# A gated MLP and a two-of-eight mixture of experts: loops written out, the next group's rating between the outputs, all biases as one product

## Chip, cores, metric

One core of one Trainium2 chip. The metric is the device time of a whole execution in microseconds, the slowest (here the only) core. Lower is better.

## What is computed

The input is 64 x 92 tokens of 64 features (`B` = 64, `T` = 92, `D` = 64) after a first stage. Nine residual stages follow, each behind a layer norm; the change touches two of them. All arithmetic is 32-bit float.

```python
def _L2_ffn_ref(x, W1, b1, Wg, bg, Wd, bd):          # C = 64, HID = 256, E = 8
    H = jax.nn.gelu(xf @ W1 + b1, approximate=False)
    probs = jax.nn.softmax((H @ Wg + bg) / TEMP, axis=-1)
    assign = jnp.argmax(probs, axis=-1)
    for e in range(Wd.shape[0]):
        y = H @ Wd[e] + bd[e]
        out = out + jnp.where((assign == e)[:, None], probs[:, e:e + 1] * y, 0.0)

def _L3_ffn_ref(x, Wg, bg, W1, b1, W2, b2):          # TOP_K = 2, E = 8
    gate_logits = xf @ Wg + bg
    top_w, top_i = jax.lax.top_k(gate_logits, TOP_K)
    top_w = jax.nn.softmax(top_w, axis=-1)
    w_dense = jnp.sum(jax.nn.one_hot(top_i, E) * top_w[..., None], axis=1)
    for e in range(E):
        h = jax.nn.gelu(xf @ W1[e] + b1[e], approximate=False)
        out = out + w_dense[:, e:e + 1] * (h @ W2[e] + b2[e])
```

So a bias row of an expert enters a token's result times the share of that expert: the sum over experts of share times bias is a product of the tokens-by-8 shares with the 8-by-64 biases.

## The kernel before

`program` runs stage after stage, with a barrier between them; tokens stand in the 92 partitions, the 64 batch rows side by side in `m.h` (residual) and `m.xn` (normed). Both stages work on groups of `G` = 4 batch rows, `NG` = 16 groups, each group's 4 x 92 tokens as the `GT` = 368 columns of one product. Each engine has its own program in a stage; they meet in semaphores. There is no scheduler: the order of the work is the order of the lines. `Chain` (L55) makes each VectorE step wait for the one before it; with `gap=True` an increment of a further semaphore stands in the queue behind it. Each engine runs a hardware loop (`Fori`) of eight turns with two groups in a body.

A 32-bit product is executed in two passes, and the trace records each pass as one MATMUL with its LDWEIGHTS; a turn (transpose) is one pass.

`Turned` (L1190 ff.) brings a group's tokens into columns: GpSimd copies them to `staged` (L1219), since the loop's address is not a constant, TensorE turns them by the identity (L1228), ScalarE copies them from PSUM to `xT` (L1236), below which one row of ones stands.

`gated_ffn` (L2044), per group: two hidden products of 368 columns (L2102), Gelu (L2134), the rating of four batch rows by 2 x 8-column products and one with a row of ones and the bias (L2111, L2112), softmax and argmax on VectorE (L2153 to L2167, the exponential on ScalarE at L2137), four output products with all eight experts side by side, 512 columns, again with one more for the bias (L2119, L2120), the chosen share times the output (L2170), the sum over experts (L2173), and the addition into `h` (L2175). The next group's turn waits on TensorE behind all of this, and `g`, the result of Gelu, has one buffer.

`top2_experts` (L2179), per group: turn, rating (L2259; the bias lies in the row below `xT`), then for each of eight experts the hidden products (L2236, one expert ahead), Gelu (L2284) and the outputs of four batch rows, each two products of 64 columns and one for the bias (L2246, L2247); VectorE chooses (L2300 to L2318), multiplies each expert's output with the share (L2323) and adds (L2327), at the end into `h` (L2329).

ScalarE's functions lie in sets of tables: Gelu and Exp each need a load (ACT_TABLE_LOAD), Copy is served by the set that is there, except at the head of a loop.

Of the kernel before, what the change touches and what calls it, by code (L numbers as in the profile page):

```python
# [15 lines left out]
T = 92  # L16
D = 64
# [2026 lines left out]
def gated_ffn(nc, m, c):  # L2044

    with Layer(nc) as ctx:
# [3 lines left out]
        bg = ctx.enter_context(nc.sbuf_tensor("gate_bg_sb", [ROWS_PE, E2], F32))  # L2050
        wd = ctx.enter_context(nc.sbuf_tensor("gate_wd_sb", [128, 2 * E2 * D], F32))
        bd = ctx.enter_context(nc.sbuf_tensor("gate_bd_sb", [ROWS_PE, E2 * D], F32))
        count = ctx.enter_context(nc.sbuf_tensor("gate_count_sb", [T, E2], F32))
        g = ctx.enter_context(nc.sbuf_tensor("gate_g", [128, 2, GT], F32))
# [7 lines left out]
        chosen = ctx.enter_context(nc.sbuf_tensor("gate_chosen", [T, G, E2], F32))  # L2062
        prod = ctx.enter_context(nc.sbuf_tensor("gate_prod", [T, 2, E2 * D], F32))
        y = ctx.enter_context(nc.sbuf_tensor("gate_y", [T, G * D], F32))
        weights = ctx.enter_context(nc.semaphore("gate_weights"))
        hidden_ready = ctx.enter_context(nc.semaphore("gate_hidden_ready"))
        act_ready = ctx.enter_context(nc.semaphore("gate_act_ready"))
        rated = ctx.enter_context(nc.semaphore("gate_rated"))
        centre_ready = ctx.enter_context(nc.semaphore("gate_centre_ready"))
        exp_ready = ctx.enter_context(nc.semaphore("gate_exp_ready"))  # L2070
        y_ready = ctx.enter_context(nc.semaphore("gate_y_ready"))
        y_read = ctx.enter_context(nc.semaphore("gate_y_read"))
        dve_gap = ctx.enter_context(nc.semaphore("gate_dve_gap"))
        steps = ctx.enter_context(nc.semaphore("gate_steps"))
        t = Turned(nc, m, ctx, "gate")
        block = ctx.block()
        ps = m.ps

        @block.sync
        def _(sp):  # L2080
            for to, name in ((w1, "gate_w1"), (b1, "gate_b1"), (wg, "gate_wg"), (bg, "gate_bg"), (wd, "gate_wd"), (bd, "gate_bd")):
                sp.dma_start(to[:, :], c[name]).then_inc(weights, 16)
            sp.dma_start(count[:, :], c["count"][:, 0:E2].broadcast_to([T, E2])).then_inc(weights, 16)

        @block.gpsimd
        def _(pool):
            t.credits(pool)
            with pool.Fori(0, NG // 2) as i:
                for u in range(2):
                    t.copy_in(pool, i * 2 + u, u)  # L2090

        @block.tensor
        def _(pe):
            pe.wait_ge(weights, 112)
            pe.wait_ge(t.ones_set, 2)
            with pe.Fori(0, NG // 2) as i:
                for u in range(2):
                    n = i * 2 + u
                    t.turn(pe, n, u)
                    pe.wait_ge(act_ready, n + 1)  # L2100
                    for k in range(2):
                        ins = nc.tensor.matmul(ps[:, 512 * (1 + k):512 * (1 + k) + GT], w1[:, k * 128:(k + 1) * 128], t.xT[:, u, :], start=True, stop=True)  # L2102
                    ins.then_inc(hidden_ready, 1)
                    pe.wait_ge(act_ready, n + 2)
                    pe.sem_inc(t.x_used, 1)

                    pe.wait_ge(centre_ready, n + 1)
                    for q in range(G):
                        out = ps[0:T, 1536 + q * E2:1536 + (q + 1) * E2]
                        for k in range(2):  # L2110
                            nc.tensor.matmul(out, g[:, k, q * T:(q + 1) * T], wg[:, k * E2:(k + 1) * E2], start=(k == 0), stop=False)  # L2111
                        ins = nc.tensor.matmul(out, m.ones[:, 0:T], bg[:, :], start=False, stop=True)  # L2112
                    ins.then_inc(rated, 1)
                    for q in range(G):

                        pe.wait_ge(y_read, n * G + q + 1)
                        out = ps[0:T, 2048 + 512 * q:2048 + 512 * (q + 1)]
                        for k in range(2):
                            nc.tensor.matmul(out, g[:, k, q * T:(q + 1) * T], wd[:, k * E2 * D:(k + 1) * E2 * D], start=(k == 0), stop=False)  # L2119
                        nc.tensor.matmul(out, m.ones[:, 0:T], bd[:, :], start=False, stop=True).then_inc(y_ready, 1)  # L2120

        @block.scalar
        def _(act):
            act.sem_inc(act_ready, 1)
            act.wait_ge(weights, 112)
            with act.Fori(0, NG // 2) as i:
                for u in range(2):
                    n = i * 2 + u
                    t.take_out(act, n, u)
                    act.wait_ge(hidden_ready, n + 1)  # L2130

                    act.wait_ge(y_ready, n * G + 1)
                    for k in range(2):
                        ins = nc.scalar.activation(g[:, k, :], ps[:, 512 * (1 + k):512 * (1 + k) + GT], ACT.Gelu, bias=b1[:, k:k + 1])  # L2134
                    ins.then_inc(act_ready, 1)
                    act.wait_ge(centre_ready, n + 2)
                    nc.scalar.activation(exps[:, :, :], centre[:, :, :], ACT.Exp).then_inc(exp_ready, 1)  # L2137

        @block.vector
        def _(dve):  # L2140
            step = Chain(dve, steps, dve_gap)
            dve.sem_inc(centre_ready, 1)
            dve.sem_inc(y_ready, 1)
            dve.sem_inc(y_read, G)
# [983 lines left out]
```

## Time and profile before

| | us |
|---|---|
| median of 3 runs (8554.78 to 8573.15) | 8557.95 |
| the profiled execution's own time | 8563.27 |
| its span, first to last instruction | 8561.5 |
| its mean granted TensorE clock | 0.802 |
| gated stage, first turn to last addition | 359.1 |
| experts stage, first turn to last operation | 488.4 |

The page gives busy time by engine (TensorE 6460.9 us, VectorE 4752.5, ScalarE 2851.9 over the whole span), the granted clock in tenths of 2.4 GHz for forty slices, and the queues. In a view by stretches each row is start:end, length, then busy time and count of PE (TensorE), PEld (its weight loads), DVE (VectorE), ACT (ScalarE) and POOL (GpSimd), the granted clock, the share of DMA and its rate. In order of time a row is start, duration, engine, line, operation, result <- operands, how many were merged, and in brackets the idle time of the engine just before it with the engine that ended it.

### The profile page before, as it was taken

To read this page: it belongs to the slowest core of one execution; us is meant where nothing else is said; L and a number is where in the kernel's file an instruction comes from. 1 tells how busy PE (TensorE), PEld (TensorE's weight loads), DVE (VectorE), ACT (ScalarE), POOL (GpSimd) and SP (SyncE) were. 2 spreads that over 40 slices of the span, in tenths; PEclk is the share of its full clock that TensorE was granted. 3 is DMA by queue.
4 is the path that set the end of the run, shared out by engine and by line. 5 is a ranking of instruction groups with operands and counts; after the bars stand their busy time and mean duration, and the time that the engine had idled before them with its cause. 6 is when DMAs were issued, how large, how long until landed. Compare 5 with 4: busy or idle time off the path is not lost. (4 is left out here: it accounts for less than half of the span.)

```text
span 8561.5 us, 210993 instructions
## 1 busy us (share of the span) xinstructions
PE 6460.9 (75%) x90890; PEld 4549.1 (53%) x90890; DVE 4752.5 (56%) x10307; ACT 2851.9 (33%) x5019; POOL 97.4 (1%) x193
## 2 busy tenths in 40 slices
PE   4977776765788852376768588888888888888798
PEld 3346665655688841253224255555555555555576
DVE  4862323228887826415874566666666666666432
ACT  2433332320000020004652144444444444444333
POOL 0000000000000000000000000000000000000000
PEclk9975555557898955566667799999999999999899
DMA  1221111111110001000000000000000000000000
GB/s 32 94 71 38 41 44 34 41 34 58 39 31 16 12 4 46 18 0 1 1 5 0 7 2 2 2 2 2 2 2 2 2 2 2 2 2 2 10 0 7
DMA packets 136068, 152.41 MB, mean 18 GB/s; under 512 B 30950, under 2 KB 115870, under 8 KB 135070
## 3 DMA queue, kind: packets, MB, share of 16 engines
q1 hardware_dynamic: 133839, 137.71, 5.8%
q8 instruction: 686, 11.24, 0.6%
q10 hardware_dynamic: 1359, 1.95, 0.1%
q14 instruction: 184, 1.51, 0.1%
HBM read 77.32 MB, written 62.50 MB: 16 GB/s over the span
## 5 line engine op out<-in xcount | busy, mean ns | idle before, releaser
L2535 PE MATMUL ps<-pal_onehot,pal_gram 128*92 128x465 f32 (+1 forms) x1536 | 752.1, 571 | 105.4 <-DVE pal_onehot L2917 105.4
L2685 ACT ACTIVATE pal_rext<-ps 92x465 f32<-92x465 f32 (+1 forms) x768 | 425.2, 554 | 694.4 <-PE ps L2535 694.4
L2917 DVE TENSOR_SCALAR pal_onehot<-ps,pal_key_sb 92x465 f32<-92x465 f32 (+1 forms) x768 | 519.6, 690 | 222.5 <-PE ps L2527 222.5
L2555 PE MATMUL ps<-pal_rel,pal_w_sb 128*128 128x450 f32 (+1 forms) x768 | 454.6, 677 | 126.9 <-DVE pal_rel L2865 126.9
L2545 PEld LDWEIGHTS ps<-pal_onehot,pal_rext 128*51 128x51 f32 x15872 | 455.1, 140 | 172.5 <-ACT pal_rext L2685 81.9
L2545 PE MATMUL ps<-pal_onehot,pal_rext 128*51 128x45 f32 x15872 | 496.4, 230 | 63.7 <-ACT pal_rext L2685 37.4
L2560 PEld LDWEIGHTS ps<-pal_heads,pal_act 128*120 128x120 f32 x2944 | 375.9, 191 | 135.4 <-issue 127.2
L2695 ACT ACTIVATE pal_act<-ps,pal_b1s 128x450 f32<-128x450 f32 (+1 forms) x384 | 249.4, 649 | 558.7 <-PE ps L2555 558.3
L1048 PE MATMUL ps<-fr_terms,ident 123*123 123x192 f32 x2304 | 434.6, 353 | 0.0
L1052 PE MATMUL ps<-fr_terms,ident 123*123 123x192 f32 (+1 forms) x1560 | 331.3, 372 | 128.9 <-DVE fr_terms L1168 128.6
L1048 PEld LDWEIGHTS ps<-fr_terms,ident 123*123 123x123 f32 x2304 | 427.8, 206 | 0.0
L2535 PEld LDWEIGHTS ps<-pal_onehot,pal_gram 128*92 128x92 f32 x1536 | 208.0, 159 | 400.0 <-DVE pal_onehot L2917 389.0
L836 DVE TENSOR_TENSOR fs_share<-ps,fs_mask 128x384 f32<-128x384 f32 x64 | 30.1, 532 | 701.4 <-PE ps L625 701.4
L2865 DVE TENSOR_TENSOR pal_rel<-ps,pal_own_sb 128x450 f32<-128x450 f32 (+1 forms) x384 | 244.3, 636 | 308.1 <-PE ps L2545 308.1
L1052 PEld LDWEIGHTS ps<-fr_terms,ident 123*123 123x123 f32 x1560 | 310.7, 220 | 148.4 <-DVE fr_terms L1168 148.3
L2560 PE MATMUL ps<-pal_heads,pal_act 128*120 128x6 f32 x2944 | 354.1, 245 | 0.0
L1101 ACT ACTIVATE fr_he<-fr_hx 123x96 f32<-123x96 f32 x128 | 36.1, 282 | 923.9 <-DVE fr_hx L1135 923.9
L1859 PE MATMUL ps<-pair_diff,pair_mlp_sb 128*32 128x368 f32 x1472 | 236.0, 696 | 121.7 <-ACT pair_diff L1938 120.7
L2527 PE MATMUL ps<-pal_spread,pal_rows 128*92 128x465 bf16 (+1 forms) x768 | 271.0, 367 | 60.8 <-DVE pal_spread L2911 60.8
L316 PE MATMUL ps<-fw_w,fw_oT 64*92 64x512 f32 (+1 forms) x384 | 294.6, 940 | 22.8 <-ACT fw_oT L330 18.5
L1996 DVE TENSOR_TENSOR pair_diff<-pair_qk 128x1472 f32<-128x1472 f32 x192 | 302.7, 1617 | 6.3 <-ACT pair_qk L1926 5.6
L1938 ACT ACTIVATE pair_diff<-pair_diff 128x1472 f32<-128x1472 f32 x192 | 263.8, 1374 | 127.2 <-DVE pair_diff L1996 124.5
(485 smaller groups left out, 12877.2 us busy)
## 6 DMA issues: line engine op xcount, KB each, us to landing
fw_fields<-fw_made SPq DMA_DIRECT2D x64, 460.0 KB
fs_xq<-fw_fields SPq DMA_DIRECT2D x32, 368.0 KB, 5.2
fr_z<-fw_z SPq DMA_DIRECT2D x32, 184.5 KB
fr_state<-fw_r SPq DMA_DIRECT2D x16, 369.0 KB
fs_xr<-fw_fields SPq DMA_DIRECT2D x32, 184.0 KB, 5.1
fs_xv<-fw_fields SPq DMA_DIRECT2D x32, 184.0 KB
fs_xw<-fw_fields SPq DMA_DIRECT2D x32, 184.0 KB, 3.0
fw_r<-fs_r SPq DMA_DIRECT2D x64, 92.0 KB, 2.8
```

Source lines behind the costliest of these rows:

```text
L316: ins = nc.tensor.matmul(ps[0:T, at:at + b - a], oT[u * D:(u + 1) * D, i % 2, :], w[u * D:(u + 1) * D, a:b], start=True, stop=True)
L1048: nc.tensor.matmul(out, one, terms[:, g, TERMS - (DH - j) * GE:TERMS - (DH - j - 2) * GE], start=False, stop=False)
L1052: ins = nc.tensor.matmul(out[:, 0:w * GE], one, terms[:, g, s * GE:(s + w) * GE], start=False, stop=(s + 2 >= n))
L1938: nc.scalar.activation(own, own, ACT.Relu).then_inc(relu_ready, 1)
L1996: nc.vector.tensor_tensor(to, q, k, ALU.subtract).then_inc(diff_ready, 1)
L2527: nc.tensor.matmul(ps[0:T, SPREAD_AT[j % 2]:SPREAD_AT[j % 2] + (hi - lo) * KM], rows[:, (j // 3) * T:(j // 3 + 1) * T], spread[:, lo * KM: ...
L2535: nc.tensor.matmul(ps[0:T, GATHER_AT[j % 2]:GATHER_AT[j % 2] + (u1 - u0) * KM], gram[:, :], onehot[:, h, u0 * KM:u1 * KM], start=True, sto ...
L2545: ins = nc.tensor.matmul(ps[h * RH:h * RH + RM, at_:at_ + RN], rext[:, h, b * RS:(b + 1) * RS, :].rearrange("t s f -> t (s f)"), onehot[:, ...
L2555: nc.tensor.matmul(ps[:, HIDDEN_AT[s % 2]:HIDDEN_AT[s % 2] + wide], w1[:, :], rel[:, s % 2, 0:wide], start=True, stop=True).then_inc(hidde ...
L2560: ins = nc.tensor.matmul(ps[0:CH, PLACE_AT + 6 * k:PLACE_AT + 6 * k + 6], hid[:, k * CH:(k + 1) * CH], heads[:, :], start=True, stop=True)
L2685: nc.scalar.activation(rext[0:T, h, u0:u1, 0:KM], ps[0:T, GATHER_AT[j % 2]:GATHER_AT[j % 2] + (u1 - u0) * KM].rearrange("t (s k) -> t s k" ...
L2917: nc.vector.tensor_scalar(onehot[0:T, h, u0 * KM:u1 * KM], ps[0:T, SPREAD_AT[j % 2]:SPREAD_AT[j % 2] + (u1 - u0) * KM], key[:, 0:1], None, ...
```

## The change

The numbers of lines and the names before are those of the section above; the changed kernel's own lines are higher from the gated stage on. Both stages are written out: sixteen groups, no loops, constant addresses. `Turned` is used in neither any more: TensorE turns straight from `m.xn`. The bias products in the ratings and outputs go. In the gated stage the rating bias is added by VectorE from a copy in all 92 partitions. The output biases of both stages become one product per group: the 92 x 32 shares of four batch rows are turned by TensorE, copied by ScalarE, and multiplied with a 128 x 256 array that holds the 8 x 64 biases four times on its diagonal; VectorE adds the result into `h`. `g`, `chosen` and `share` have two buffers. The order in the programs changes: group n + 1's turn, hidden product and rating stand between group n's outputs. Of the gated stage:

```diff
         @block.tensor
...
+            def rate(n):
+                pe.wait_ge(act_ready, n + 1)
...
+                for q in range(G):
+                    for k in range(2):
+                        ins = nc.tensor.matmul(ps[0:T, R_BANK + q * E2:R_BANK + (q + 1) * E2], g[:, n % 2, k, q * T:(q + 1) * T], wg[:, k * E2:(k + 1) * E2], start=k == 0, stop=k == 1)
+                ins.then_inc(rated, 1)
...
+            def bias(n):
+                pe.wait_ge(chosenT_ready, n + 1)
+                nc.tensor.matmul(ps[0:T, B_AT:B_AT + G * D], chosenT[:, :], bd[:, :], start=True, stop=True).then_inc(bias_ready, 1)
...
+            turn_x(0)
+            hidden(0)
+            rate(0)
+            for n in range(NG):
+                output(n, 0)
+                if n + 1 < NG:
+                    turn_x(n + 1)
+                output(n, 1)
+                if n + 1 < NG:
+                    hidden(n + 1)
+                output(n, 2)
+                turn_chosen(n)
+                output(n, 3)
+                if n + 1 < NG:
+                    rate(n + 1)
+                bias(n)
...
+            copy_x(0)
+            gelu(0)
+            for n in range(NG):
+                exponential(n)
+                if n + 1 < NG:
+                    copy_x(n + 1)
+                    gelu(n + 1)
+                copy_chosen(n)
...
+            for n in range(NG):
+                choose(n)
+                for q in range(G):
+                    take(n, q)
+                group = m.h[:, n * (G * D):(n + 1) * (G * D)]
+                step(nc.vector.tensor_tensor(group, group, y[:, :], ALU.add))
+                dve.wait_ge(bias_ready, n + 1)
+                nc.vector.tensor_tensor(group, group, ps[0:T, B_AT:B_AT + G * D], ALU.add).then_inc(bias_read, 1)
```

`choose` is the old order of operations with the addition of the bias in front. Of the experts stage:

```diff
+            def output(n, e):
+                i = n * E2 + e
+                pe.wait_ge(act_ready, i + 1)
+                if i >= 2:
+                    pe.wait_ge(y_read, i - 1)
...
+            turn_x(0)
+            rate(0)
+            hidden(0, 0)
+            for n in range(NG):
+                for e in range(E2):
+                    if e + 1 < E2:
+                        hidden(n, e + 1)
+                    elif n + 1 < NG:
+                        hidden(n + 1, 0)
+                    if e == 1:
+                        turn_share(n)
+                    if e == 2:
+                        bias(n)
+                    if e == 3 and n + 1 < NG:
+                        turn_x(n + 1)
+                    if e == 5 and n + 1 < NG:
+                        rate(n + 1)
+                    output(n, e)
...
+            for n in range(NG):
+                for e in range(E2):
+                    gelu(n, e)
+                    if e == 1:
+                        copy_share(n)
+                    if e == 4 and n + 1 < NG:
+                        copy_x(n + 1)
+                    if e == 6 and n + 1 < NG:
+                        exponential(n + 1)
...
+            for n in range(NG):
+                group = m.h[:, n * (G * D):(n + 1) * (G * D)]
+                for e in range(E2):
+                    take(n, e)
+                    if e == 3:
+                        dve.wait_ge(bias_ready, n + 1)
+                        nc.vector.tensor_tensor(group, group, ps[0:T, B_AT:B_AT + G * D], ALU.add).then_inc(bias_read, 1)
+                        dve.wait_ge(bias_read, n + 1)
+                    if e == 5 and n + 1 < NG:
+                        choose(n + 1)
+                    if e == 6 and n + 1 < NG:
+                        divide(n + 1)
```

TensorE in the gated stage, one group's start before: the turn, hidden product and rating stand together.

```order
L1228 MATMUL ps<-ident,gate_staged 64x92 x4
L1230 REGISTER_ALU
L2102 MATMUL ps<-gate_xT,gate_w_sb 128x368 x2
L2111 MATMUL ps<-gate_wg_sb,gate_g 92x8 x2
L2112 MATMUL ps<-gate_bg_sb,ones 92x8
L2111 MATMUL ps<-gate_wg_sb,gate_g 92x8 x2
L2112 MATMUL ps<-gate_bg_sb,ones 92x8
```

TensorE in the gated stage, one whole group of the change (its own lines; L2142 are the outputs, L2134 the rating of the next group).

```order
L2142 MATMUL ps<-gate_wd_sb,gate_g 92x512 x2
L2114 MATMUL ps<-ident,xn 64x92 x4
L2142 MATMUL ps<-gate_wd_sb,gate_g 92x512 x2
L2122 MATMUL ps<-gate_xT,gate_w_sb 128x368 x2
L2142 MATMUL ps<-gate_wd_sb,gate_g 92x512 x2
L2148 MATMUL ps<-ident,gate_chosen 32x92
L2142 MATMUL ps<-gate_wd_sb,gate_g 92x512 x2
L2134 MATMUL ps<-gate_wg_sb,gate_g 92x8 x8
L2152 MATMUL ps<-gate_bd_sb,gate_chosenT 92x256
```

The next group's turn, hidden product and rating each stand behind an output of this group; the choice is turned before the last output.

ScalarE in the experts stage at the border of two groups before (L2284 Gelu, L1236 the copy of x, L2277 the exponential).

```order
L2284 ACTIVATE moe_g<-ps,moe_b_sb 128x368 x2
L1233 REGISTER_ALU
L1235 REGISTER_ALU
L1236 ACTIVATE moe_xT<-ps 64x368
L2277 ACT_TABLE_LOAD
L2277 ACTIVATE moe_exp<-moe_centre 92x32
L2279 ISA
L2284 ACT_TABLE_LOAD
L2284 ACTIVATE moe_g<-ps,moe_b_sb 128x368 x2
```

ScalarE in the experts stage of the change (its own lines; L2404 Gelu, two for each expert, L2395 the copy of x, L2409 the exponential, L2415 the copy of the turned shares).

```order
L2415 ACTIVATE moe_shareT<-ps 32x92
L2404 ACTIVATE moe_g<-ps,moe_b_sb 128x368 x6
L2395 ACTIVATE moe_xT<-ps 64x368
L2404 ACTIVATE moe_g<-ps,moe_b_sb 128x368 x4
L2409 ACT_TABLE_LOAD
L2409 ACTIVATE moe_exp<-moe_centre 92x32
L2404 ACT_TABLE_LOAD
L2404 ACTIVATE moe_g<-ps,moe_b_sb 128x368 x6
```

The exponential of the next group, with its two table loads, now stands before the Gelu of the last expert (number 7), the copy of x before that of expert 5. In both stages no table load stands before the copy of x any more.

## Rows read from the trace of the kernel before

**Rows 1.** The page: first line, granted clock by slice, the queue of instructions.

```profile
span 8561.5 us, 210993 instructions
...
PEclk9975555557898955566667799999999999999899
...
q8 instruction: 686, 11.24, 0.6%
```

**Rows 2.** The two stages as stretches: length, busy times and counts, granted clock.

```profile
4470.20:4829.30 359.10, 295.66 (x896) 143.82 (x896) 155.72 (x464) 78.96 (x104) 5.57 (x14) 0.79 0.00 0
8050.20:8538.60 488.40, 454.94 (x3776) 375.03 (x3776) 153.00 (x624) 182.65 (x320) 7.57 (x14) 0.95 0.00 0
```

**Rows 3.** Order of time, gated stage, fifth group: start, duration, engine, line, operation.

```profile
4564.83 1.28 ACT L2134 ACT_TABLE_LOAD   x1 [1.66 <-PE ps L2102]
4566.12 1.03 ACT L2134 ACTIVATE gate_g<-ps,gate_b_sb 128x368 f32<-128x368 f32 x2
...
4567.29 0.75 PE L2111 MATMUL ps<-gate_wg_sb,gate_g 128*92 128x8 f32 x4 [2.57 <-ACT gate_g L2134]
...
4570.97 3.70 PE L2119 MATMUL ps<-gate_wd_sb,gate_g 128*92 128x512 f32 x4
...
4571.15 0.19 DVE L2153 TENSOR_REDUCE gate_small<-ps 92x4 f32<-92x32 f32 x1 [7.75 <-PE ps L2112]
...
4576.41 0.69 DVE L2170 TENSOR_TENSOR gate_prod<-ps,gate_chosen 92x512 f32<-92x512 f32 x1 [1.99 <-PE ps L2120]
...
4577.14 1.03 DVE L2173 TENSOR_REDUCE gate_y<-gate_prod 92x64 f32<-92x512 f32 x1
...
4578.91 1.88 PE L2119 MATMUL ps<-gate_wd_sb,gate_g 128*92 128x512 f32 x4
...
4581.49 1.88 PE L2119 MATMUL ps<-gate_wd_sb,gate_g 128*92 128x512 f32 x4
...
4586.24 0.42 DVE L2175 TENSOR_TENSOR h<-h,gate_y 92x256 f32 x1
```

**Rows 4.** Stretches of 1 us in the same group.

```profile
4567.00:4568.00 1.00, 0.71 (x5) 0.74 (x6) 0.00 (x0) 0.98 (x2) 0.00 (x0) 0.50 0.00 0
...
4577.00:4578.00 1.00, 1.00 (x3) 0.32 (x2) 0.97 (x2) 0.00 (x0) 0.00 (x0) 1.00 0.00 0
```

**Rows 5.** Order of time, experts stage, one expert at full clock.

```profile
8067.25 0.42 DVE L2323 TENSOR_TENSOR moe_prod<-ps,moe_share 92x256 f32<-92x256 f32 x1 [2.35 <-PE ps L2247]
...
8068.55 1.03 ACT L2284 ACTIVATE moe_g<-ps,moe_b_sb 128x368 f32<-128x368 f32 x2 [2.20 <-PE ps L2236]
...
8068.81 0.49 PE L2246 MATMUL ps<-moe_w_sb,moe_g 128*92 128x64 f32 x4
...
8069.30 0.49 PE L2246 MATMUL ps<-moe_w_sb,moe_g 128*92 128x64 f32 x4
...
8070.48 0.42 DVE L2323 TENSOR_TENSOR moe_prod<-ps,moe_share 92x256 f32<-92x256 f32 x1 [2.35 <-PE ps L2247]
```

**Rows 6.** Order of time, experts stage, second to third group.

```profile
8111.03 0.48 PE L1228 MATMUL ps<-ident,moe_staged 92*64 92x92 f32 x4
8111.61 1.28 ACT L1236 ACT_TABLE_LOAD   x1 [3.25 <-PE ps L1228]
...
8113.43 0.82 PE L2259 MATMUL ps<-moe_wg_sb,moe_xT 128*92 128x8 f32 x8 [1.92 <-ACT moe_xT L1236]
...
8115.37 0.23 ACT L2277 ACTIVATE moe_exp<-moe_centre 92x32 f32<-92x32 f32 x1 [1.99 <-DVE moe_centre L2306]
8115.62 1.28 ACT L2284 ACT_TABLE_LOAD   x1
...
8117.99 0.54 PE L2246 MATMUL ps<-moe_w_sb,moe_g 128*92 128x64 f32 x4 [1.17 <-ACT moe_g L2284]
```

**Rows 7.** Order of time: first rating read (gated), first hidden products (experts).

```profile
4482.20 0.19 DVE L2153 TENSOR_REDUCE gate_small<-ps 92x4 f32<-92x32 f32 x1 [19.51 <-PE ps L2112]
...
8054.17 4.66 PE L2236 MATMUL ps<-moe_xT,moe_w_sb 128*128 128x368 f32 x8
```

More of the change, by code:

```diff
@@ L2086, in _ @@
         def _(pool):
[L2087 to L2090, printed above, removed]
+            nc.gpsimd.memset(xT[D:ROWS_PE, :, :], 0.0).then_inc(cleared, 1)
+            pool.wait_ge(cleared, 1)
+            nc.gpsimd.memset(chosenT[:, :], 0.0).then_inc(cleared, 1)
         @block.tensor
         def _(pe):
-            pe.wait_ge(weights, 112)
[L2095 to L2120, printed above, removed]
@@ L2122, in _, with copy_x @@
         @block.scalar
         def _(act):
-            act.sem_inc(act_ready, 1)
-            act.wait_ge(weights, 112)
[L2126 to L2137, printed above, removed]
+            def copy_x(n):
+                act.wait_ge(x_turned, n + 1)
+                if n >= 2:
+                    act.wait_ge(hidden_ready, n - 1)
+                nc.scalar.activation(xT[0:D, n % 2, :], ps[0:D, X_BANK:X_BANK + GT], ACT.Copy).then_inc(x_ready, 1)
@@ new lines, in gelu, with exponential @@
+            def gelu(n):
+                act.wait_ge(hidden_ready, n + 1)
+                if n >= 2:
+                    act.wait_ge(y_ready, (n - 1) * G)
+                for k in range(2):
+                    ins = nc.scalar.activation(g[:, n % 2, k, :], ps[:, H_BANK + 512 * k:H_BANK + 512 * k + GT], ACT.Gelu, bias=b1[:, k:k + 1])
+                ins.then_inc(act_ready, 1)
+            def exponential(n):
+                act.wait_ge(centre_ready, n + 1)
+                nc.scalar.activation(exps[:, :, :], centre[:, :, :], ACT.Exp).then_inc(exp_ready, 1)
@@ L2248, in output, with turn_share @@
                 ins.then_inc(y_ready, 1)
[L2250 to L2266 removed]
+            def turn_share(n):
+                pe.wait_ge(share_ready, n + 1)
+                nc.tensor.transpose(ps[0:G * E2, S_AT:S_AT + T], share[:, n % 2, :, :].rearrange("t q e -> t (q e)"), m.ident[0:T, 0:T]).then_inc(share_turned, 1)
@@ new lines, in gelu, with exponential @@
+            def gelu(n, e):
+                i = n * E2 + e
+                act.wait_ge(hidden_ready, i + 1)
+                if i >= 2:
+                    act.wait_ge(y_ready, i - 1)
+                for k in range(2):
+                    at = H_BANK + (e % 2) * 1024 + 512 * k
+                    ins = nc.scalar.activation(g[:, e % 2, k, :], ps[:, at:at + GT], ACT.Gelu, bias=b1[:, 2 * e + k:2 * e + k + 1])
+                ins.then_inc(act_ready, 1)
+            def exponential(n):
+                act.wait_ge(centre_ready, n + 1)
+                nc.scalar.activation(exps[:, :, :], centre[:, :, :], ACT.Exp).then_inc(exp_ready, 1)
```

331 lines of the change are left out of this document (196 added, 135 removed).

## The prediction, made before the changed kernel ran

> **What bounds the kernel now.** I read the page first (its clock row stands between 5 and 8 in the middle of the span and at 9 or 8 towards the end [rows 1]), then the two stages as stretches, then single groups in order of time. The change touches two of the stages and nothing else: the gated MLP, 4470.2 to 4829.3, and the two-of-eight experts, 8050.2 to 8538.6. Together they are 847.5 us of a span of 8561.5 [rows 2]. TensorE looks busy in both, 295.7 of 359.1 us and 454.9 of 488.4 us, and its mean granted clock is 0.79 and 0.95. Each stage is sixteen groups of four batch rows.
>
> One gated group is a chain, not a stream [rows 3]. ScalarE loads the Gelu table (1.28 us) after the hidden product and then applies Gelu. TensorE stands still for 2.57 us until that ends. It then rates in 24 passes, which take 4570.97 - 4567.29 = 3.68 us, or 0.153 us each, because the clock is at 0.50, that is 1.2 GHz [rows 4]. VectorE has waited 7.75 us for the rating. It works from 4571.15 to 4576.41 - 1.99 = 4574.42, which is 3.27 us of choosing, and then waits 1.99 us for the first output product. The clock is back at 1.00 (2.4 GHz) by 4577. From there one output block of six passes takes 4581.49 - 4578.91 = 2.58 us, so 0.43 a pass. VectorE needs less for one: 0.69 + 1.03 us and two gaps of 0.04, so 1.79. A first rating at 4482.20 [rows 7] and the fifth at 4571.15 give 22.2 us a group.
>
> In the experts stage TensorE is the bound [rows 5]. One expert takes 8070.48 - 8067.25 = 3.23 us. A batch row's six short passes take 8069.30 - 8068.81 = 0.49, so 0.082 a pass. An expert's 24 of them are 1.96 and its hidden product is the other 1.27. ScalarE needs 1.03 of each 3.23 and VectorE 0.42 twice. Between groups there is a hole [rows 6]: turn, a table load at a loop head (1.28), 1.92 us of TensorE idle, the rating, then 1.17 us of idle for the first Gelu behind another table load.
>
> **The change, part by part.** *Gated stage.* Per group the product with the turned shares replaces 4 x 2 rating passes and 4 x 2 output passes. TensorE's work at full clock becomes output 16 x 0.43 = 6.9, rating 16 x 0.082 = 1.3, hidden 1.3, turning four blocks 4 x 0.082 = 0.3, turning the choice 0.1, bias product 0.4 (two passes of 256 columns, half of a 512-column pass each): 10.3 us. The last two have no row: the turn lies between a short pass (0.08) and a 512-column one (0.43), the bias product between 0.16 and 0.86. I take the rows nearest in columns; TensorE has slack here, so both ends cost nothing.
>
> VectorE per group: choosing 3.27 (one new addition of 0.19 + 0.04 for the bias, two increments in the queue fewer, taken as even; from -0.2 to +0.2), a gap of 0.04, four times 1.79 = 7.16, and two additions into h of 0.42 + 0.04: 11.4 us. That is more than 10.3, so **VectorE becomes the bound here** if the rating is ready. It is: from the start of a choice the exponential is done at 0.9 (three small operations and its own 0.23), the copy of x at 1.5 (0.5 lie between the end of the load and the rating in rows 6), hidden ends at 2.8, output 2 at 4.5, output 3 at 6.3 (the turn of the choice stands between them, at 4.5, behind the 3.3 of choosing) and the rating at 7.6, against 11.4. ScalarE's two table loads lie beside that. TensorE idles 1.1 us once a group, before the hidden product, in place of two holes of some 2 us. The half clock stands in the 8-column passes behind the 2.57 us hole and is gone some 7 us of unbroken passes later [rows 3, 4]; the stage's mean of 0.79 says that this is the rule. Neither the hole nor the 3.68 us of narrow passes remains in that length, so I take 2.4 GHz from the second group on.
>
> Start of the stage: the first rating was read at 4482.20 [rows 7]. The copy of x no longer waits for a table load (-1.28), Gelu's load now runs beside the hidden product (-1.28), eight cold passes fall (-1.23): 4478.4. In the first group the outputs are still cold and VectorE waits some 3.5 us more. Stage end: 4478.4 + 16 x 11.4 + 3.5 = 4664.3 against 4829.3: **-165 us**.
>
> *Experts stage.* Eight short passes fall per expert, 8 x 0.082 = 0.65, so an expert takes 2.57 and eight take 20.6. A group adds turn 0.3, rating 8 x 0.082 = 0.7, share turn 0.1, bias product 0.4: 1.5. ScalarE gets a new place to be late. After Gelu 6 it loads Exp's table, waits for the centred ratings, computes (0.23) and loads Gelu's table again (1.28) before Gelu 7. Let 0 be the end of output 5. VectorE takes it until 1.1 (0.2 of latency, two times 0.42 and gaps) and has copied the ratings, found the maxima and centred at 1.9. Exp ends at 2.2, the load at 3.5, Gelu 7 at 4.6. TensorE would want output 7 at 2.6 + 1.2 = 3.8: a stall of 0.9 (0 if the ratings come before the take, 1.7 if both lag). So a group is 20.6 + 1.5 + 0.9 = 23.0. The first hidden product began at 8054.17 and took 4.66 us for its eight cold passes, 2 us more than later ones [rows 7]; it starts 1.28 earlier, as the load goes. So 8052.9 + 16 x (20.6 + 0.5) + 15 x (1.0 + 0.9) + 2 cold + 1.5 behind the last output (an interval, two operations of 0.42 and the sum into h) = 8422.5, against 8538.6: **-116 us**.
>
> GpSimd's copies of x go; no engine waits for them in these rows: 0. The bias arrays are half as large and one small one is spread over 92 partitions; between 1 us earlier and 1 later: 0.
>
> Sum: -281 us. The profiled execution took 8563.3 (its span 8561.5), 5 us over the median of 8558.0. So 8282 for it, and **8278 us** for the median.
>
> **Two rules of the skill.** A table load occupies ScalarE 4564.83 to 4566.12, where Gelu starts: 1.28 us and nothing behind it [rows 3]. The Trainium skill ("ScalarE: Activation LUTs", What ACT_TABLE_LOAD costs) adds a drain of about 1.38 us to each such switch. By that the late Gelu 7 would be later by two drains, 2.8 us in 15 groups, some +41 us.
>
> At the loop head of the experts stage, TensorE's first turn (8111.03) has no idle time in front of it [rows 6]; only ScalarE pays there, with a table load. I give the absence of branches nothing. The Trainium skill ("Runtime: NRT & Kernel Launch", Instruction fetch mechanics) says that a taken branch outside the fetched pages stalls until its page is there; by it unrolling would gain more than my sum. No such stall shows, so nothing is added.
>
> **Rivals.**
> 1. *The clock stays mixed in the gated stage*, at its 0.79. Then TensorE needs 10.3 / 0.79 = 13.0 a group and bounds: 16 x 1.6 = +26, 8304. For: today it falls in each group. Against: the hole that precedes each fall goes, and the experts stage, with shorter holes, has 0.95.
> 2. *Straight code must be fetched.* The program's 210993 instructions came in at least 686 packets, some 308 a packet; 0.6% of 16 engines' span is 1.2 us for each [rows 1]. TensorE executes 2 x 4672 instructions in both stages now [rows 2] and would execute some 7000, the other engines perhaps 1600: 28 packets, +34 if none is hidden: 8312. Against: a packet's 154 short passes keep TensorE at work for 12.6 us.
> 3. *A table switch costs twice its row*, a second 1.28 us standing behind each load: 2 x 1.28 x 15 = +38, 8316. The row speaks against it. It is what the drain in the Trainium skill ("ScalarE: Activation LUTs", What ACT_TABLE_LOAD costs) would look like.
> 4. *The rating is not really ahead*: some wait ties choosing behind the outputs, and each gated group is 10.3 + 3.3 = 13.6: 16 x 2.2 = +35, 8313. The order of instructions speaks against it.
> 5. *Slower*: with two thirds of the passes and no dense 512-column bias work, the clock stays at 1.2 GHz in both stages. Gated 20.6 a group, +147; experts 22.1 more a group less the stall, +339: 8764. This decides against the change from the point where a share s = 58% of TensorE's work in both runs at the low level (16 x 22.1 s + 16 x 10.3 s, less the 17 of slack, = 281). Against: the short passes take 0.082 us now, not the 0.153 of the low level [rows 3, 5], and the holes shrink.
>
> **How the numbers follow.** Forecast 0.75, rival 1 0.12, rival 2 0.05, rival 3 0.02, rival 4 0.03, rival 5 0.03. Low end: no stall in the experts (-14), 0.2 less choosing a group (-3), 5 for the other stages: 8256. High end: past rivals 1 to 4 (at most 8316) by the same 5 or so: 8322. A measurement of this kernel tells about 0.2% (17 us) from no change. Faster 0.96, within 0.2% 0.01, slower 0.03.
>
> **What would show it.** Gated: choices start 11.4 us apart, VectorE waits for TensorE almost nowhere, the granted clock is above 0.95 after the first group, the stage ends near 4664. Experts: VectorE's takes are 2.57 apart, one ScalarE wait of TensorE near 0.9 us a group before output 7, groups 23.0 apart. It is wrong if the clock rows show 0.50 inside the groups, if choosing waits for the rating, or if takes stay 3.2 apart.

## The result and the profile after

The changed kernel took 8327.7 us (median of three, 8310.2 to 8346.3) against 8558.0: ratio 0.973, 95% interval 0.969 to 0.977. That is 2.7% faster, 50 us above the forecast and 6 us outside its range. The profiled execution is the slowest of the three, 8346.3 us.

The page of the changed kernel first: span, granted clock in 40 slices, the queue of instructions (compare [rows 1]).

```profile
span 8344.5 us, 207529 instructions
...
PEclk9985555555898966566668799899898999999999
...
q8 instruction: 709, 11.62, 0.6%
```

The clock row says where to look. From the 24th slice on, where it was 9 in all but one, it now has three 8s in the middle of a stage that the change does not touch. So I cut both executions at the first reduction of each layer's norm and read three stretches as windows: gated stage, palette stage, experts stage, each with its norm (length; busy time of TensorE, its weight loads, VectorE, ScalarE and GpSimd with counts; granted clock; share and rate of DMA). After:

```profile
4448.20:4667.10 218.90, 172.98 (x688) 85.21 (x688) 182.71 (x503) 76.21 (x115) 0.89 (x2) 0.90 0.01 4
4667.10:7918.20 3251.10, 2769.28 (x37904) 1812.56 (x37904) 2011.97 (x5459) 1471.48 (x2434) 0.00 (x0) 0.92 0.01 2
7918.20:8322.00 403.80, 360.36 (x2800) 285.69 (x2800) 175.86 (x631) 187.13 (x339) 1.60 (x3) 0.95 0.02 5
```

Before, the same three:

```profile
4439.90:4829.50 389.60, 295.66 (x896) 143.82 (x896) 174.32 (x471) 84.11 (x107) 7.73 (x18) 0.76 0.01 2
4829.50:8019.30 3189.80, 2694.32 (x37904) 1758.94 (x37904) 2009.83 (x5460) 1470.76 (x2434) 0.00 (x0) 0.94 0.01 2
8019.30:8539.00 519.70, 454.94 (x3776) 375.05 (x3776) 171.56 (x631) 187.80 (x323) 9.73 (x18) 0.93 0.01 4
```

Gated: 389.6 to 218.9, -170.7. Experts: 519.7 to 403.8, -115.9. Between them the palette stage, the same 37904 passes by the same code, took 3251.1 in place of 3189.8: **+61.3**. TensorE was busy 75 us longer in it, at a mean clock of 0.92 instead of 0.94. The stages ahead of the gated one, untouched too, took 8.3 more. The sum is -217.0, and the two profiled executions differ by 8563.3 - 8346.3 = 217.0.

Inside the edited stages the steps can be read off. Gated stage, sixteen groups; from one choice of VectorE to the next in order of time:

```profile
4509.51 0.18 DVE L2216 TENSOR_TENSOR gate_logits<-ps,gate_bg_sb 92x32 f32<-92x32 f32 x1
...
4510.43 0.18 DVE L2221 TENSOR_REDUCE gate_small<-gate_exp 92x4 f32<-92x32 f32 x1 [0.30 <-ACT gate_exp L2191]
...
4510.77 1.28 ACT L2186 ACT_TABLE_LOAD   x1
...
4512.79 0.69 DVE L2240 TENSOR_TENSOR gate_prod<-ps,gate_chosen 92x512 f32<-92x512 f32 x1
...
4520.39 0.42 DVE L2252 TENSOR_TENSOR h<-h,ps 92x256 f32<-92x256 f32 x1
4520.73 0.18 DVE L2216 TENSOR_TENSOR gate_logits<-ps,gate_bg_sb 92x32 f32<-92x32 f32 x1
```

A period of 4520.73 - 4509.51 = 11.22 us (22.2 before [rows 3]; 11.20 over the later groups), and no wait of VectorE for TensorE in it; the 7.75 and 1.99 us of [rows 3] are gone. (Behind the first choice VectorE waits for TensorE three times in the whole stage, 2.2 us together.) The only wait here is 0.30 for the exponential.

Experts stage, the border of two groups, ScalarE's side and what it holds up:

```profile
8018.15 1.28 ACT L2409 ACT_TABLE_LOAD   x1
...
8020.02 0.19 DVE L2437 COPY moe_gates<-ps 92x32 f32<-92x32 f32 x1
...
8020.87 0.23 ACT L2409 ACTIVATE moe_exp<-moe_centre 92x32 f32<-92x32 f32 x1 [1.43 <-DVE moe_centre L2442]
...
8021.12 1.28 ACT L2404 ACT_TABLE_LOAD   x1
...
8022.41 1.95 ACT L2404 ACTIVATE moe_g<-ps,moe_b_sb 128x368 f32<-128x368 f32 x4
...
8023.49 1.52 PE L2356 MATMUL ps<-moe_w_sb,moe_g 128*92 128x64 f32 x16 [0.62 <-ACT moe_g L2404]
```

TensorE's 1.92 and 1.17 us of idle time of [rows 6] have become one of 0.62. Gelu starts 10 ns behind its table load. Groups are 22.93 us apart, experts 2.57 (3.23 in [rows 5]) where nothing else stands between them. What the new products cost TensorE can be read where they stand:

```profile
8028.71 0.24 PE L2361 MATMUL ps<-ident,moe_share 92*32 92x92 f32 x1
8028.80 1.45 PE L2356 MATMUL ps<-moe_w_sb,moe_g 128*92 128x64 f32 x16
...
8031.37 0.59 PE L2366 MATMUL ps<-moe_b_sb,moe_shareT 128*92 128x256 f32 x2
8031.80 1.44 PE L2356 MATMUL ps<-moe_w_sb,moe_g 128*92 128x64 f32 x16
```

From start to start the turn of the shares takes 0.09 us and the bias product 0.43, 0.52 together.

### The profile page after: what moved, and what is told of

Its sections match the earlier page's. It is cut to its first block and busy times, and to the rows that moved or that the text cites. A ratio compares the mean times of both kernels' runs of the same rounds, so it can differ in the third digit from the quotient of the medians.

```text
span 8344.5 us, 207529 instructions
## 1 busy us (share of the span) xinstructions
PE 6314.3 (76%) x89706; PEld 4457.9 (53%) x89706; DVE 4767.8 (57%) x10339; ACT 2843.8 (34%) x5043; POOL 82.5 (1%) x162
## 5 line engine op out<-in xcount | busy, mean ns | idle before, releaser
L2717 PEld LDWEIGHTS ps<-pal_heads,pal_act 128*120 128x120 f32 x2944 | 397.3, 201 | 140.0 <-issue 132.3
L2717 PE MATMUL ps<-pal_heads,pal_act 128*120 128x6 f32 x2944 | 373.7, 252 | 0.0
```

What stands on the lines that cost most here:

```text
L2717: ins = nc.tensor.matmul(ps[0:CH, PLACE_AT + 6 * k:PLACE_AT + 6 * k + 6], hid[:, k * CH:(k + 1) * CH], heads[:, :], start=True, stop=True)
```

## Experiments

All read one question: what lengthens a stage that nobody edited? I cut the palette stage into its 64 blocks, one for each batch row, by the start of one VectorE operation that each has once (the one that fills `pal_spread`). Its loop runs six rounds of ten blocks, so the jump back lies in blocks 11, 21, 31, 41 and 51 counted from 0. Lengths of blocks 11 to 16 (us), worked out from the trace:

```
before            58.1 47.7 47.8 47.8 47.8 47.8
after             54.3 47.8 57.1 46.9 60.1 47.8
pe_96             58.1 47.8 47.8 47.8 47.8 47.8
palette_unrolled  47.8 47.8 47.8 47.8 47.8 47.8
```

In most blocks TensorE's clock falls to 1.2 GHz for 3.4 us, about 29 us in, behind a stretch in which VectorE and TensorE take turns. In the changed kernel it sometimes stays there. Windows of TensorE alone, block 13, in the kernel before (ahead of the fall, in it, behind it), then in the changed one:

```profile
5561.00:5566.00 5.00, 3.46 (x57) 1.00 0.01 3
5566.50:5569.50 3.00, 3.00 (x42) 0.50 0.00 0
5570.50:5593.50 23.00, 19.47 (x330) 1.00 0.01 2
```

```profile
5395.00:5400.00 5.00, 3.46 (x57) 1.00 0.00 0
5401.00:5424.00 23.00, 23.00 (x202) 0.50 0.01 2
5425.00:5430.00 5.00, 3.86 (x136) 1.00 0.01 3
```

The work ahead of the fall is the same, 57 passes and 3.46 us busy in 5. Before, the clock is back after the short fall, and 23 us behind it hold 330 passes; after, 23 us hold 202, TensorE 100% busy at 0.50. Such a block costs 57.1 - 47.8 = 9.3 us. The changed kernel's profile has seven falls of over 20 us among its blocks, the one before none. That says what happens, not why.

**1. Each half of the change alone, the changed kernel again, and a pause.**

gated_alone is the kernel before with the new `gated_ffn` and its array; experts_alone the same with the new `top2_experts`; after_again has no edit. pause_162, where `idle` is a block of 38 memsets on VectorE, each waited for:

```diff
         gated_ffn(nc, m, c)
+        idle(nc, xn[:, 0:F], 38)
         layer_norm(nc, m, h[:, :], xn[:, 0:F], "pal_ln")
```

> Only the gated stage is changed; the experts stage is as before. Three theories on the 61 us that the palette stage, whose code is the same, took more in the profiled execution after. PHASE: the palette stage's clock falls where a stretch with little TensorE work meets the moment at which the clock is set, so its length wanders by tens of us from execution to execution and with every shift ahead of it. LASTING: the gated stage's dense work at 2.4 GHz leaves the palette stage a lower clock. PLACE: straight code moved the palette stage's loops, and that costs. All three: gated stage near 219 us from its norm to the next (-171), experts stage 520. PHASE: palette anywhere from 3180 to 3270, time 8370 to 8440. LASTING and PLACE: palette 3240 to 3260 in every execution, time near 8450.

> Only the experts stage is changed, the last of the program; everything ahead of it is as before. All theories: experts stage 404 us (-116), period of a group 22.93. LASTING: the palette stage stays at 3190, the time is 8558 - 116 = 8442. PLACE: the same, unless code behind the stage counts too. PHASE: palette 3180 to 3270, and the executions spread over 20 us and more.

> The changed kernel once more, nothing edited. PHASE: the palette stage of this execution differs from 3251.1 by 10 us or more, and the times spread over 8290 to 8350. LASTING and PLACE: 3251 within 5 us again; the spread of 36 us that the first three times had must then come from other stages.

> The changed kernel with 38 fills of a scratch array on VectorE between the gated stage and the norm of the palette stage, some 162 us in which TensorE does nothing (4.3 us each by the count of elements). All: time as after, plus the pause. LASTING: the rest gives the clock back, palette 3190 to 3200, so only +100 in all. PLACE: palette 3251, +162. PHASE: palette again another length between 3180 and 3270.

Measured (median, five rounds; the kernel before 8569.1 on that chip) and stages from the profile:

| kernel | us | lowest to highest | gated | palette | experts with the store |
|---|---|---|---|---|---|
| before (first profile) | 8558.0 | 8554.8 to 8573.2 | 389.6 | 3189.8 | 542.2 |
| after (first profile) | 8327.7 | 8310.2 to 8346.3 | 218.9 | 3251.1 | 426.3 |
| gated_alone | 8444.5 | 8417.4 to 8483.5 | 219.9 | 3237.9 | 542.2 |
| experts_alone | 8459.6 | 8440.1 to 8464.6 | 389.5 | 3189.7 | 425.6 |
| after_again | 8324.9 | 8292.2 to 8356.3 | 219.1 | 3247.6 | 426.4 |
| pause_162 | 8518.4 | 8495.8 to 8528.3 | 386.4 | 3268.0 | 426.7 |

The halves add up in their own stages. The palette stage is long in all four kernels with the new gated stage and 3189.7 without it, so chance (PHASE as I had put it, free to land anywhere) is out as the whole story, though the times of the kernels with the new stage spread over 33 to 66 us and those of the others here over 24 at most. LASTING fell: 167 us in which TensorE does nothing gave nothing back (palette stage 3268.0 where 3190 to 3200 was expected). PLACE was left.

**2. The place of the loop.** What a straight gated stage changes for the palette stage is how many instructions stand ahead of its loop: 1184 more on TensorE, 124 on ScalarE, 470 on VectorE (counted in the built programs). At the loop head all three engines stand still, released by nothing that the profile shows ("issue"). TensorE in order of time at block 11, before:

```profile
5451.34 0.58 PE L2545 MATMUL ps<-pal_onehot,pal_rext 128*51 128x45 f32 x8 [2.86 <-issue]
...
5454.28 3.70 PE L2545 MATMUL ps<-pal_onehot,pal_rext 128*51 128x45 f32 x80 [2.36 <-issue]
```

and in the changed kernel:

```profile
5289.01 2.48 PE L2702 MATMUL ps<-pal_onehot,pal_rext 128*51 128x45 f32 x52 [3.09 <-issue]
...
5292.23 1.79 PE L2702 MATMUL ps<-pal_onehot,pal_rext 128*51 128x45 f32 x36 [0.74 <-issue]
```

One stall of 2.6 to 3.2 us at the jump, and a second one, 8 passes later and 2.2 to 2.9 us long in the kernel before, 52 passes later and 0.5 to 1.0 us in the changed one. In both kernels the second stall stands behind the same pass at all five heads. The Trainium skill ("Runtime: NRT & Kernel Launch", Instruction fetch mechanics) says that a taken branch to a page not held forces its fetch, and that instructions come in blocks of 256; it calls the crossing of a block's boundary mostly hidden. The first agrees with these rows, 2.6 to 3.2 us at each jump. The second stall I read as such a crossing, and there the measurement decides: it is not hidden when it comes 8 passes behind the jump (2.2 to 2.9 us), and only in part after 52.

So I moved the loop without touching its work, by idle increments of a spare semaphore at the start of the palette stage:

```diff
         def _(pe):
+            for _ in range(352):
+                pe.sem_inc(spare, 1)
             pe.wait_ge(weights, LOADED)
```

all_placed has 352, 388 and 42 of them on TensorE, ScalarE and VectorE of the changed kernel, which brings the distances from 1184, 124 and 470 to 1536, 512 and 512; pe_placed has only the 352. before_moved has 160, 124 and 470 in the kernel before.

> The changed kernel with idle increments of a spare semaphore (352 on TensorE, 388 on ScalarE, 42 on VectorE) at the start of the palette stage, where all three wait for weights for some 50 us. They put the stage's loop at the same distance from a multiple of 512 instructions as in the kernel before. PLACE (the loop's place in the instruction stream sets how long the engines stand at each loop head, and so how later blocks meet the clock's falls): second stall of TensorE behind each loop head back from about 0.8 to about 2.4 us; no block of 57 us with a fall of 24 us; palette stage 3190 within 5; time 8265 to 8290 with a spread under 25. LASTING is out already (a pause of 167 us gave nothing back). CHANCE (the falls are luck): palette 3220 to 3270 as in the four runs with the new gated stage.

> The same for TensorE alone; ScalarE's and VectorE's loops stay where the change put them. PLACE by TensorE's stream alone: palette 3190 as in all_placed. PLACE by another engine's: palette above 3220 here and 3190 in all_placed. CHANCE: above 3220 in both.

> The kernel before with 160, 124 and 470 such increments on TensorE, ScalarE and VectorE: its loop stands as in the changed kernel, nothing else differs. PLACE: palette stage 3235 to 3270 in place of 3190, blocks of 57 us with falls of 24 us, second stall behind a loop head near 0.8; time 8600 to 8640 against 8569 for the kernel before. CHANCE: 3190, time within 10 us of before.

before_moved: 8625.0 us (8607.3 to 8678.1), ratio 1.008 (1.0055 to 1.011), palette stage 3258.0. 32.8 us of this are the increments' own: the first block begins 112.1 us into the stage instead of 79.3. Behind that, 3145.9 against 3110.5, with five falls of over 20 us, where the kernel before has none. So the old kernel gets the long falls from the increments alone, and loses 35 us by them in this profile.

all_placed 8327.1 and pe_placed 8328.1: no faster than the changed kernel, and palette stages of 3244.9 and 3244.0. Taken by the total, PLACE had failed. But the first block begins at 120.8 and 122.1 us: the increments take 42 us, which I had costed at nothing. Behind it the blocks take 3124.1 and 3121.9 against 3171.8, no fall is over 20 us, and the second stall is back at 2.4 to 2.9. The times spread over 21 us in each. ScalarE's and VectorE's places make no difference.

**3. The place without its cost, and the loop without a head.** 96 increments bring the distance to 1280 = 5 x 256 and nearly fit into the wait for weights (first block at 82.4 us). palette_unrolled changes one number, which turns six rounds of ten blocks into one of 62:

```diff
-BODY = 10
+BODY = 62
```

> The changed kernel with 96 increments of a spare semaphore on TensorE at the start of the palette stage; they lie within the 50 us in which it waits for weights and cost nothing there (352 of them moved the first block by 42 us). PLACE: TensorE's loop then stands 1280 instructions later than before instead of 1184 (352 made it 1536, with a second stall of 2.4 to 2.9 us behind each loop head and no fall of 20 us or more). If distances that are multiples of 256 give the same place, the second stall is 2.4 to 2.9 us, no fall is over 14 us, the palette stage takes 3200 and the kernel 8275 to 8290. If only multiples of 512 do, the palette stage stays at 3235 to 3260 and the kernel at 8327.

> The changed kernel with BODY = 62: the palette stage's loop has one round, so no engine jumps back in it. PLACE: the five lengthened blocks at the loop heads go (36 us in the kernel before, 48 in the changed one). If only a loop head starts the long falls, every block is 47.8, the palette stage 3150, the kernel 8245. If long falls come by themselves as the fall creeps later in the block, some blocks of 57 us stay and the stage takes 3170 to 3230. CHANCE or fetching of straight code: no gain, 3250 and more.

pe_96: **8277.0 us** (8269.6 to 8295.3), ratio 0.966 (0.9645 to 0.967), 50 us less than the changed kernel. That is the predicted time, but the kernel before took 8569.8 on this chip: the gain is 293 us where 280 were predicted. Palette stage 3193.7, no long fall. Order of time at its loop head:

```profile
5299.82 0.41 PE L2706 MATMUL ps<-pal_onehot,pal_rext 128*51 128x45 f32 x4 [2.85 <-issue]
```

then 2.54 us of idle time. palette_unrolled: 8257.5 (8234.4 to 8259.1), ratio 0.963 (0.961 to 0.964), palette stage 3168.0: 59 of 63 blocks are 47.8 us, none has a long fall. I had expected 3150. Two blocks of some 51 us (+6.6), 71.2 us behind the start of the last block in place of 65.4, and a start 1.5 us later are 14 of the 18.

**4. Is the gated stage innocent otherwise, and how does the place act?**

> The kernel before with BODY = 62, so that the palette stage has no loop head, whatever the code ahead of it. PLACE: palette stage 3168 within 6 as in palette_unrolled, so the two differ by the change's own two stages alone: 8257.5 + 170.7 + 115.9 = 8544. If the new gated stage also harmed the palette stage by something else than the loop's place, this stage comes out at 3150 or less and the kernel under 8530.

> The changed kernel with 32 increments on TensorE at the start of the palette stage. With none the second stall came after 52 passes and was about 0.8 us, with 96 after 4 to 9 passes and 2.5 to 3.0. PLACE as a matter of where in the stream the engine must wait: after 52 - 16 = 36 passes, with a stall between, 1.2 to 1.9 us; the palette stage anywhere between 3193 and 3260. If the place worked in another way the stall would stand at 52 passes or be gone.

> The same with 160. The place is 64 instructions further than with 96. Either the stall wraps to a later boundary (after 41 passes, near 1.2 us, if one comes every 128 instructions; after some 100 passes or none at all, if every 256), and the palette stage goes back above 3220, or places above 96 are all as good and it stays at 3194 to 3203.

before_unrolled: 8528.5 (8512.8 to 8536.3), the kernel before 8555.3 on that chip, ratio 0.997. My 8544 came from the other chip's 8570; less its own reference it is -27 us for a palette stage of 3165.1, 25 less than 3189.8. The changed kernel has 3168.0 without loop heads. So with no jump in it the palette stage is the same to 3 us behind the old gated stage and the new one, and the new stage harms it by nothing that remains when the jumps are gone.

pe_32, then pe_160, order of time at block 11:

```profile
5263.84 1.80 PE L2706 MATMUL ps<-pal_onehot,pal_rext 128*51 128x45 f32 x36 [2.71 <-issue]
```

```profile
5284.94 4.05 PE L2706 MATMUL ps<-pal_onehot,pal_rext 128*51 128x45 f32 x88 [3.19 <-issue]
```

| increments | passes ahead of the second stall | its length, five heads | falls over 20 us | palette from first block | time |
|---|---|---|---|---|---|
| 0 (after) | 52 | 0.5 to 1.0 | 7 | 3171.8 | 8327.7 |
| 32 | 36 | 1.0 to 1.6 | 3 | 3142.5 | 8325.1 |
| 96 | 4 | 2.5 to 3.1 | 0 | 3111.3 | 8277.0 |
| 160 | none seen | none | 8 | 3165.9 | 8319.3 |

Sixteen passes for 32 instructions, 48 for 96: the stall stands at a fixed place in the stream, and the passes ahead of it hide a part of it. It does not come every 128 instructions, or pe_160 would show one after 4 - 32 + 64 = 36 passes; its row of 88 is unbroken. The surprise is the order: the longer the stall, the better the stage. pe_160 saves some 2.7 us at each head against pe_96 and loses 55 over the stage. The stall itself is not the cost. My reading is that it sets the moment at which the next blocks, 47.8 us each to a few hundredths, meet the clock's falls.

Falls and stage lengths are those of one profiled execution per kernel, and executions of one kernel differ: pe_32's profile is the fastest of its four (8290.3, median 8325.1), pe_96's the slowest of its five (8295.3, median 8277.0). The whole set bears the place out all the same. Seven profiles have a second stall of 2.2 to 3.2 us after 4 or 8 passes (before, experts_alone, all_placed, pe_placed, pe_96 and the two built on it in part 5): from the first block on 3107.3 to 3124.1 us, and one fall of over 20 us among all seven. The eight others with loop heads take 3142.5 to 3187.3 and have 3 to 9 such falls each. The time at which the stage starts does not sort them: near 4667 us stand all_placed (4666.8) of the seven and after (4667.1) of the eight, near 4830 before (4829.5) of the seven, before_moved (4831.1) and pause_162 (4830.9) of the eight. The place does not decide alone: the one fall, 27.3 us, is in choice_early, which has the place of pe_96. Nor does the spread of times follow the falls closely. It is 21 to 26 us in pe_96, all_placed, pe_placed and palette_unrolled and 33 to 71 in the eight, but 15 in choice_early with its fall, 38 in sum_on_pool and 42 in nine executions of the kernel before, whose profiles have none.

**5. Sizes in the two edited stages.** experts_bias_each takes the bias product back in the experts stage:

```diff
-                        ins = nc.tensor.matmul(ps[0:T, at:at + D], g[:, e % 2, k, q * T:(q + 1) * T], w2[:, (2 * e + k) * D:(2 * e + k + 1) * D], start=k == 0, stop=k == 1)
+                        ins = nc.tensor.matmul(ps[0:T, at:at + D], g[:, e % 2, k, q * T:(q + 1) * T], w2[:, (2 * e + k) * D:(2 * e + k + 1) * D], start=k == 0, stop=False)
+                    ins = nc.tensor.matmul(ps[0:T, at:at + D], m.ones[:, 0:T], b2[:, e * D:(e + 1) * D], start=False, stop=True)
```

without `turn_share`, `copy_share`, `bias` and VectorE's addition. choice_early and sum_on_pool are pe_96 with one edit each (in the second the new lines are GpSimd's, and y has two buffers):

```diff
-                    if e == 5 and n + 1 < NG:
+                    if e == 4 and n + 1 < NG:
                         choose(n + 1)
```

```diff
-                step(nc.vector.tensor_tensor(group, group, y[:, :], ALU.add))
...
+                pool.wait_ge(bias_read, n + 1)
+                nc.gpsimd.tensor_tensor(group, group, y[:, n % 2, :], ALU.add).then_inc(y_added, 1)
```

> The changed kernel with the bias products of each expert as before (one short pass per batch row with the ones, which are two passes in the prediction's count, so eight per expert) and without the product of turned shares. By the prediction's 0.082 us a pass: expert 2.57 + 0.65 = 3.22, group 22.93 + 5.2 - 0.5 = 27.6, experts stage 404 + 16 x 4.7 = 479. Rival: TensorE isn't the bound there and the stage stays below 420. The palette stage stands as in the changed kernel: 3235 to 3260.

> pe_96 with one more edit, in the experts stage: the next group's choice on VectorE comes after take 4 instead of take 5. The ratings are ready some 1.4 us before VectorE reads them now; Exp runs as soon as its table is in, Gelu 7 comes 1.4 us earlier, and the stall of 0.62 us before output 7 goes: experts stage 404 - 15 x 0.6 = 395, group 22.3, kernel 9 us under pe_96. Rival: take 5 is late then and TensorE waits for it, group 22.9 or more.

> pe_96 with one more edit, in the gated stage: the sum of the chosen outputs goes into h on GpSimd instead of VectorE, behind VectorE's addition of the biases. VectorE bound by 0.46 us of this in each group: period 11.20 - 0.46 = 10.74, stage 16 x 0.46 = 7 us shorter. Rival: GpSimd's operation slows VectorE's by as much as it saves: 11.2 or more.

> The changed kernel with BODY = 62 and with the experts' choice after take 4. Both gains add up if they are of separate stages: 8257.5 - 12.7 = 8245. A mixed effect would leave it at 8257.

experts_bias_each: 8382.2 us, ratio 0.978 (0.976 to 0.980). Groups 26.99 apart where I expected 27.6, stage +66.5 for +75. An expert is 3.23 again. What I had overlooked is the stall: with longer outputs no TensorE row behind the stage's start waits for ScalarE, so the 0.62 us before output 7 go, and 5.2 - 0.5 - 0.6 = 4.1 is the measured 26.99 - 22.93 = 4.06. Of the 116 us, some 66 are the biases and 50 the order of the work.

choice_early: 8264.2 (8261.5 to 8276.6), ratio 0.9644, 12.8 under pe_96, experts stage with the store 412.9 for 425.6. Order of time: Exp runs right behind its load, and behind the stage's start no TensorE row has a wait for ScalarE any more.

```profile
7959.50 1.28 ACT L2409 ACT_TABLE_LOAD   x1
...
7960.80 0.23 ACT L2409 ACTIVATE moe_exp<-moe_centre 92x32 f32<-92x32 f32 x1
...
7961.04 1.28 ACT L2404 ACT_TABLE_LOAD   x1
```

Groups went from 22.93 to 22.08; the stall's 0.62 is most of the 0.85, the rest I did not trace.

sum_on_pool: 8281.4 (8267.3 to 8304.9), no different from pe_96. The gated stage went from 219.7 to 217.6 where 7 was expected. GpSimd's operation runs beside the next choice and slows one of its steps:

```profile
4531.02 0.72 POOL L2107 TENSOR_TENSOR h<-h,gate_y 92x256 f32<-92x256 f32 x1 [10.33 <-DVE h L2259]
```

```profile
4531.29 0.49 DVE L2225 TENSOR_TENSOR gate_centre<-gate_logits,gate_small 92x32 f32<-92x32 f32 x1
```

0.49 in place of 0.19 in the same operation without it: 0.30 of the 0.46 are lost again. The period falls only from 11.20 to 11.06.

both_edits (the changed kernel with BODY = 62 and choice_early's edit): **8225.3** (8211.2 to 8231.7), ratio 0.961 (0.959 to 0.962), the fastest that ran. On this chip the kernel before took 8555.3; less that it is -330 us, where 8245 against the 8569.8 of the other chip was -325. Palette stage 3164.7, experts 412.0 with the store: the gains add up.

## Why the prediction was wrong

**The step that failed** stands at the start: "The change touches two of the stages and nothing else", with "5 for the other stages" as all that the range allowed. The edit moved TensorE's instructions of a third stage by 1184, and that stage, 37% of the span, lost 61 us in the profiled execution. Predicted for the profiled execution: 8282; measured: 8346; of the 64 between, +61 stand in the palette stage, +8 in the stages ahead, -6 in the gated stage. With the loop back at a good place (pe_96) the kernel takes 8277, 293 less than the kernel before on the same chip.

I had looked at a loop head, that of the experts stage, seen TensorE without idle time there [rows 6], and given the absence of branches nothing. The reading was right for that loop, two groups long. It was not for the palette loop, whose head stood in the same trace with 2.86 and 2.36 us of "issue" idle time. The fetch rule was the nearest warning, and I had weighed it only as a gain that might come on top, at one place.

**Point by point.**
- Gated stage -165, measured -170.7. VectorE is the bound, as said: 11.2 us a group for 11.4, no wait for TensorE; the experiment on GpSimd shows that the bound moves only by what VectorE really sheds. First group 2.1 us extra for 3.5.
- The clock there: 1.00 from 4490 to 4663, the last 4 us of the stage excepted, as said; rival 1 falls, and rival 5 with it.
- Experts stage -116, measured -115.9, group 22.93 for 23.0. The stall stands before output 7 as said, 0.62 for 0.9; the turn and the bias product take 0.52 for 0.5.
- Rival 2, code that must be fetched: 23 packets more, no "issue" gap of that kind in the two straight stages, and the palette stage written out straight got faster, not slower. Straight code is cheap here; jumps are not.
- Rival 3, a second price for a table switch: Gelu begins at 8022.41, the load ends at 8022.40. The drain of about 1.38 us that the Trainium skill ("ScalarE: Activation LUTs", What ACT_TABLE_LOAD costs) adds to a switch, some 41 us here by my estimate, does not appear.
- Rival 4: behind the first, no choice waits for a rating.

**What stays open.** That the place of the loop brings the long falls or keeps them away is shown in both directions, with choice_early's one fall as the exception. That it does so through the moment at which a block's thin stretch meets the clock is argued, not shown. The traces give one sign for it. Leave out blocks 11, 21, 31, 41 and 51, the first two and the last: in all profiles together 819 falls began 28.5 to 29.48 us into their block, and not one lasted over 11 us; of the 106 that began 29.49 to 31 us in, 32 lasted 23.9. The few of 27.3 or 30.7 us began at 27.9. Why one block recovers after 3.4 us and another with the same 57 passes ahead only after 24 no run separated. Nor is the swing of the fast-weights stage, 2903 to 2932 us over all profiles in code that never changed, explained.

## What to carry to other kernels

An edit reaches every stage behind it through the instruction stream: before trusting "the rest is untouched", look for loops behind the edit, read the "issue" idle time at their heads, and widen the range by what their clock can do. When a stage without an edit changes its time, cut it into its repeats and list their lengths; regular repeats with a few long ones point at the loop head and the clock, not at the work. A jump that comes few times can be written out straight (here one number, 27 us in the kernel before), and an experiment that pads a stream must account for the padding itself, or a true theory looks refuted.

## What the hardware showed unexpectedly

- A jump back in a long loop costs TensorE 2.6 to 3.2 us and a second stall of up to 3.2 us, which shrinks to 0.5 to 1.0 when 52 passes lie between; VectorE loses 2.3 to 2.7 and ScalarE 2.1 to 2.7 at the same head.
- TensorE stayed at 1.2 GHz for 23 us while 100% busy, behind the same work after which it elsewhere recovered in 3.4 us.
- A shorter stall went with a longer stage: from the first block on 3165.9 us with no second stall seen, 3111.3 with one of 2.5 to 3.1 us at each head (one profile each).
- Idle increments of a semaphore are not free: the first block begins 92.1 us into the stage with 160 on TensorE and 122.1 with 352, 0.16 us for each.
- A GpSimd addition of 92x256 (0.72 us) beside a VectorE operation of 92x32 stretched that from 0.19 to 0.49.
